# Routing, experts and final sum in one block, with the routing's normalization one sequence ahead

**Profile.** How to read it: one execution, slowest core, us unless ns; L and a number is a source line. 1 busy time by engine, 2 the same in 40 slices (tenths; PEclk the granted TensorE clock), 3 DMA queues, 4 the chain that set the end, 5 groups by cost and what they waited for, 6 DMA issues and landing times. The chain is left out here.

```text
span 3318.0 us, 57789 instructions
## 1 busy us (share of the span) xinstructions
PE 2656.5 (80%) x17422; PEld 1236.4 (37%) x17429; DVE 2287.1 (69%) x4399; ACT 1645.4 (50%) x2897; POOL 1256.1 (38%) x1900
## 2 busy tenths in 40 slices
PE   3767755999999999999779999999999994553551
PEld 1333321444444444444224444444444442332330
DVE  5999955777777777778267777777777762664224
ACT  2545531565656565656515656656566564441110
POOL 4354423333434333433133333333333332356562
PEclk8888875999999999999869999999999997776675
DMA  1500001001010011110011011010110100000436
GB/s 53 187 6 13 6 5 59 26 34 46 20 51 32 30 49 35 35 44 16 3 58 40 21 49 38 32 49 22 48 40 21 49 11 7 19 15 10 111 94 169
DMA packets 138047, 137.41 MB, mean 41 GB/s; under 512 B 39611, under 2 KB 104153, under 8 KB 137728
## 3 DMA queue, kind: packets, MB, share of 16 engines
q1 hardware_dynamic: 127488, 122.28, 11.3%
q0 software_dynamic: 10240, 11.25, 1.1%
HBM read 79.44 MB, written 63.05 MB: 43 GB/s over the span
## 5 line engine op out<-in xcount | busy, mean ns | idle before, releaser
L1243 ACT ACTIVATE s_pt<-s_scoreT 128x512 f32<-128x512 f32 x2048 | 1110.9, 596 | 748.6 <-PE s_scoreT L1354 596.1
L997 DVE TENSOR_REDUCE s_mg<-s_score 128x32 f32<-128x1024 f32 x1024 | 1243.2, 1223 | 263.7 <-PE s_score L1316 232.6
L1361 PE MATMUL s_psV<-s_pt,s_v_aug 128*64 128x512 f32 x4096 | 1069.7, 596 | 1.3 <-ACT s_oT L1227 0.9
L1316 PE MATMUL s_score<-s_ka,s_qa 96*64 96x512 bf16 x4096 | 651.1, 394 | 53.5 <-DMA s_qa<-parts_dram 32.4
L1354 PE MATMUL s_scoreT<-s_qa,s_ka 99*64 99x512 bf16 x4096 | 650.9, 384 | 49.4 <-ACT s_pt L1243 38.2
L1354 PEld LDWEIGHTS s_scoreT<-s_qa,s_ka 99*64 99x64 bf16 x4096 | 239.7, 109 | 601.5 <-ACT s_pt L1243 407.2
L898 POOL TENSOR_TENSOR s_mg<-s_mg,s_mx 128x512 f32<-128x512 f32 x64 | 67.0, 1047 | 1012.9 <-DVE s_mx L1004 1012.9
L1361 PEld LDWEIGHTS s_psV<-s_pt,s_v_aug 128*64 128x64 f32 x4096 | 301.0, 136 | 174.3 <-ACT s_oT L1227 22.2
L1316 PEld LDWEIGHTS s_score<-s_ka,s_qa 96*64 96x64 bf16 x4096 | 246.6, 111 | 269.3 <-DVE s_mg L997 70.9
L1611 POOL DMA_INDIRECT slot_x<-s_rows,s_slot_b x128 | 126.5, 988 | 124.2 <-DVE s_slot_b L1719 84.9
L891 POOL TENSOR_TENSOR s_mg<-s_mg 128x256 f32<-128x256 f32 (+4 forms) x320 | 126.3, 395 | 68.9 <-issue 16.6
(11 more groups left out here) (267 smaller groups left out, 3262.6 us busy)
## 6 DMA issues: line engine op xcount, KB each, us to landing
parts_dram<-s_parts SPq DMA_DIRECT2D x32, 768.0 KB, 3.3
s_ka<-parts_dram SPq DMA_DIRECT2D x128, 96.0 KB
s_qa<-parts_dram SPq DMA_DIRECT2D x128, 96.0 KB
slot_x<-s_empty SPq DMA_DIRECT2D x16, 516.0 KB
s_xe<-slot_x SPq DMA_DIRECT2D x32, 258.0 KB
pair_y<-s_empty SPq DMA_DIRECT2D x16, 512.0 KB
s_ka<-parts_dram SPq DMA_DIRECT2D x128, 64.0 KB
s_qa<-parts_dram SPq DMA_DIRECT2D x128, 64.0 KB
```

The costliest lines, as they stand in the source:

```text
L997: dve.tensor_reduce(mg[s % 2][:, i, :], score[:, i % 2, :, :].rearrange("p b n -> p (b n)").rearrange("p (g n) -> p g n", g=GROUPS), AX.X, ...
L1243: act.activation(pt[:, h, i % 2, :], scoreT[:, h, :], ACT.Exp, scale=SCALE).then_inc(exp_done, 1)
L1316: last = pe.matmul(score[c * TILE:(c + 1) * TILE, i % 2, half, :], qa[r][0:KROWS, h, bass.ts(2 * t + c, TILE)], ka[r][0:KROWS, h, bass.ts( ...
L1361: last = pe.matmul(psV[h * VW:(h + 1) * VW, :], v_aug[p][:, t, h, :], pt[:, h, i % 2, :], start=(t == 0), stop=(t == TPB - 1))
```

**Timings so far.**

| | before |
|---|---|
| time, median of 3 runs (lowest to highest) | 3314.2 us (3312.66 to 3316.63) |
| profiled execution: time / span | 3319.79 us / 3318.0 us |
| TensorE busy | 2656.5 us (80%) |
| VectorE busy | 2287.1 us (69%) |
| ScalarE busy | 1645.4 us (50%) |
| GpSimd busy | 1256.1 us (38%) |
| scatter to slot_x, GpSimd, 128 of them | 126.5 us busy, 988 ns each |
| scatter to pair_y, GpSimd, 128 of them | 124.4 us busy, 972 ns each |

**Task.**

```python
h = h + _L1_attn_ref(...)          # ends with attn_out @ w_out + b_out
xf = layernorm(h).reshape(-1, 128)             # 8192 tokens
scores = sigmoid(xf @ gate_w.T)                # 64 experts
top_scores, top_idx = top_k(scores, 2)
top_scores = top_scores / (top_scores.sum(-1) + 1e-20) * 2.5
pos = ...                                      # rank of the pair within its expert
buf[expert, pos] = xf rows, for pos < 256      # CAP = 256, the rest is dropped
y = (silu(buf @ w1) * (buf @ w3)) @ w2         # for each expert, hidden width 64
routed = sum over k of y[expert, pos] * top_scores
shared = silu(xf @ sw1) * (xf @ sw3) @ sw2
return h + shared + routed
```

**Modification.** The three stages become functions that return their parts for each engine, and one block runs the parts one after the other on each engine. What held stages apart are now semaphores: the sync engine waits for all scatters to slot_x before it loads the experts' rows, and for all scatters to pair_y before it loads pairs. The four PSUM tensors of two banks are shared: psX and psH of the experts lie in psT and psA, psY in psC and in the one that holds logits and ranks. The first four experts' pairs of weights are loaded before that wait, at the start of the block. ScalarE runs a one-column Sigmoid before the experts.

In the routing, the residual, statistics, scale and normalization of sequence f + 1 stand in step f, and the staging and the projection are two sequences ahead. The rings of rows and slots have 4 places (before 3). b_out is added by TensorE into psA, and GpSimd's additions to H_tok are gone. psC is computed before psA. The order within a step of each engine is in the diff.

```diff
-    ROUNDS = 3
+    ROUNDS = 4
 # GpSimd
-                for f in range(BATCH):
-                    pool.tensor_tensor(H_tok[:, bass.ts(f, TPB), :], H_tok[:, bass.ts(f, TPB), :],
-                                       b_out[:, :].rearrange("p (o c) -> p o c", o=1).broadcast_to([P, TPB, D]),
-                                       ALU.add).then_inc(biased, 1)
 # VectorE
-                def step(f, b):
-                    if f is not None:
-                        front_residual(f)
-                    if b is not None:
-                        route_clamp(b)
-                    if f is not None:
-                        front_scale(f)
-                    if b is not None:
-                        route_scores(b)
-                        route_choose(b)
-                    if f is not None:
-                        front_shared(f)
-                    if b is not None:
-                        route_slots(b)
-                    if f is not None:
-                        front_out(f)
+        def step(f, b):
+            ahead = f is not None and f < BATCH - 1
+            if b is not None:
+                route_clamp(b)
+            if ahead:
+                front_residual(f + 1)
+            if b is not None:
+                route_scores(b)
+                route_choose(b)
+            if ahead:
+                front_scale(f + 1)
+            if f is not None:
+                front_shared(f)
+            if b is not None:
+                route_slots(b)
+            if f is not None:
+                front_out(f)
+
+        front_residual(0)
+        front_scale(0)
+        side_by_side(step)
 # ScalarE
+        def step(f, b):
+            if f is not None:
+                act.wait_ge(xf_turned, f + 1)
+                act.activation(xfT[:, :], psT[:, :], ACT.Copy).then_inc(xf_copied, 1)
+            if b is not None:
+                act.wait_ge(clamped, b + 1)
+                act.activation(score[:, :, :], score[:, :, :], ACT.Exp, scale=-1.0).then_inc(gate_exp, 1)
+            if f is not None:
+                if f < BATCH - 1:
+                    spread(f + 1)
+                act.wait_ge(shared_in, f + 1)
+                act.activation(sg[:, :], psA[:, :], ACT.Sigmoid).then_inc(shared_sig, 1)
+                if f < BATCH - 2:
+                    copy_a(f + 2)
+                if f < BATCH - 1:
+                    normalize(f + 1)
+                if f < BATCH - 3:
+                    stage(f + 3)
+                if f < BATCH - 1:
+                    double(f + 1)
 # TensorE
+        def project(f):
+            pe.wait_ge(a_copied, f + 1)
+            for h in range(2):
+                pe.matmul(psA[:, bass.ts(h, HALF)], ident[:, :],
+                          b_out[:, :].rearrange("p (o c) -> p o c", o=1).broadcast_to([P, HALF // D, D]),
+                          start=True, stop=False)
+            for j in range(TPB):
+                last = pe.matmul(psA[:, bass.ts(j, D)], aT[:, bass.ts(j, P)], w_out[:, :], start=False,
+                                 stop=j % (HALF // D) == HALF // D - 1)
+            last.then_inc(projected, 1)
...
+        def step(f, b):
+            if f is not None:
+                pe.wait_ge(xf_ready, f + 1)
+                if f > 0:
+                    pe.wait_ge(out_done, f)
+                turn(psT, rows[f % ROUNDS][0][:, :, 0:D]).then_inc(xf_turned, 1)
+                pe.wait_ge(xf_copied, f + 1)
+                wide(psC, w_s3[:, :], xfT)
+                if f < BATCH - 1:
+                    pe.wait_ge(summed_up, f + 2)
+                wide(psA, w_s1[:, :], xfT).then_inc(shared_in, 1)
+                if f > 0:
+                    pe.wait_ge(clamped, f)
+                by_token(ps_logits, xfT, w_gate[:, :], EXPERTS).then_inc(logits, 1)
+                if f < BATCH - 2:
+                    turn_a(f + 2)
+            if b is not None:
+                rank(b)
+            if f is not None:
+                pe.wait_ge(shared_g, f + 1)
+                if f < BATCH - 2:
+                    pe.wait_ge(a_copied, f + 3)
+                by_token(psT, gT, w_s2[:, :], D).then_inc(shared_out, 1)
+                if f < BATCH - 2:
+                    project(f + 2)
+
+        turn_a(0)
+        project(0)
+        turn_a(1)
+        pe.wait_ge(summed_up, 1)
+        project(1)
+        side_by_side(step)
 # experts, sync engine
+        for r in range(RING):
+            load_weights(r, r)
+        slots_filled(sp)
+        for r in range(RING):
+            load_rows(r, r)
```

More of the change, by code:

```diff
@@ L1476 @@
 DROPPED = float(4 * SLOTS_ALL)
-def stage_route(nc, io, H_tok, ACC, ident, weights, slot_x):
-    ROUNDS = 3
-    with ExitStack() as ctx:
[L1485 to L1573, removed]
@@ new lines, in stage_experts, with sbs, sem, each_round @@
+def stage_experts(nc, ctx, banks, io, ident, slot_x, pair_y, slots_filled):
+    RING = 4
+    BANKS = 2
+    SUB = 2 * (CAP // P)
+    def sbs(name, shape, dt=F32):
+        return [ctx.enter_context(nc.sbuf_tensor(f"s4_{name}{r}", shape, dt)) for r in range(RING)]
+    def sem(name):
+        return ctx.enter_context(nc.semaphore("s4_" + name))
+    xe = sbs("xe", [P, SUB, ROW])
+    w1 = sbs("w1", [P, 2, EH])
+    w3 = sbs("w3", [P, 2, EH])
+    w2 = sbs("w2", [2 * EH, D])
+    xeT = sbs("xeT", [P, SUB * P])
+    sg = sbs("sg", [2 * EH, CAP])
+    gT = sbs("gT", [2 * EH, CAP])
+    ye = sbs("ye", [P, SUB, D])
+    bank_pairs = [[b[:, bass.ts(h, HALF)] for h in range(2)] for b in banks[0:2]]
+    psX = bank_pairs[0]
+    psH = [b.rearrange("p (k c) -> p k c", k=2) for b in bank_pairs[1]]
+    psY = [b[:, :].rearrange("p (e c) -> p e c", e=2) for b in banks[2:4]]
+    loaded = [sem(f"loaded{r}") for r in range(RING)]
+    turned = sem("turned")
+    copied = sem("copied")
+    hidden = sem("hidden")
+    sig = sem("sig")
+    gated = sem("gated")
+    out_ready = sem("out_ready")
+    y_ready = sem("y_ready")
+    stored = [sem(f"stored{r}") for r in range(RING)]
+    N_LOAD = 4
+    ROUNDS = EXPERTS // 2 // RING
+    row = "(u p) c -> p u c"
+    GROUPS = [range(g * BANKS, (g + 1) * BANKS) for g in range(RING // BANKS)]
+    def each_round(eng, work):
+        work(0, True)
+        for i in range(1, ROUNDS):
+            work(i, False)
+    def on_sync(sp):
+        def load_rows(r, n):
+            sp.dma_start(xe[r][:, :, :], slot_x[bass.ts(n, 2 * CAP), :].rearrange(row, p=P)).then_inc(loaded[r], 16)
+        def load_weights(r, n):
+            sp.dma_start(w1[r][:, :, :], io["w1"][bass.ts(n, 2), :, :].rearrange("e c h -> c e h")).then_inc(loaded[r], 16)
+            sp.dma_start(w3[r][:, :, :], io["w3"][bass.ts(n, 2), :, :].rearrange("e c h -> c e h")).then_inc(loaded[r], 16)
+            sp.dma_start(w2[r][:, :], io["w2"][bass.ts(n, 2), :, :].rearrange("e h c -> (e h) c")).then_inc(loaded[r], 16)
+        for r in range(RING):
[3 more added lines that the diff above has]
+            load_rows(r, r)
+        for i in range(ROUNDS - 1):
+            for r in range(RING):
+                n = i * RING + r
+                sp.wait_ge(stored[r], (i + 1) * (16 * SUB))
+                load_rows(r, n + RING)
+                load_weights(r, n + RING)
+    def on_gpsimd(pool):
+        for i in range(ROUNDS):
+            for r in range(RING):
+                pool.wait_ge(loaded[r], (i + 1) * (16 * N_LOAD))
+                pool.wait_ge(y_ready, i * RING + r + 1)
+                for u in range(SUB):
+                    pool.indirect_dma_start(
+                        out=pair_y, out_offset=bass.IndirectOffsetOnAxis(ap=xe[r][:, u, D:ROW].bitcast(I32), axis=0),
+                        in_=ye[r][:, u, :], in_offset=None,
+                        bounds_check=SLOTS_ALL - 1, oob_is_err=False).then_inc(stored[r], 16)
+    def on_tensor(pe):
+        def work(i, first):
+            for group in GROUPS:
+                for r in group:
+                    pe.wait_ge(loaded[r], (i + 1) * (16 * N_LOAD))
+                    for u in range(SUB):
+                        last = pe.transpose(psX[r % BANKS][:, bass.ts(u, P)], xe[r][:, u, 0:D], ident[:, :])
+                    last.then_inc(turned, 1)
+                for r in group:
+                    pe.wait_ge(copied, i * RING + r + 1)
+                    for k, w in enumerate((w1, w3)):
+                        for e in range(2):
+                            last = pe.matmul(psH[r % BANKS][e * EH:(e + 1) * EH, k, :], w[r][:, e, :],
+                                             xeT[r][:, bass.ts(e, CAP)], start=True, stop=True)
+                    last.then_inc(hidden, 1)
+                for r in group:
+                    pe.wait_ge(gated, i * RING + r + 1)
+                    if not (first and r < BANKS):
+                        pe.wait_ge(y_ready, i * RING + (r - BANKS + 1))
+                    for u in range(SUB):
+                        e, t = u // 2, u % 2
+                        last = pe.matmul(psY[r % BANKS][:, e, bass.ts(t, D)], gT[r][e * EH:(e + 1) * EH, bass.ts(t, P)],
```

(266 more changed lines are left out.)

413 lines of the change are left out of this document (261 added, 152 removed).

**After the run.** Run time went down by 1.2%.

| | before | after |
|---|---|---|
| median of 4 runs each, same chip | 3315.4 us (3312.7 to 3323.1) | 3276.6 us (3275.2 to 3277.8) |
| ratio, 95% interval | | 0.9879 (0.9862 to 0.9897) |
| profiled execution: time / span | 3319.8 / 3318.0 us | 3277.7 / 3275.9 us |
| GpSimd busy | 1256.1 us | 1236.4 us |
| granted TensorE clock, mean of the span | 0.891 | 0.899 |

The account below looks back on a forecast made before the run. The prediction took the routing to be limited in turns by a sequence's chain and GpSimd's scatters, with GpSimd's 23.5 us setting the pace after the change. Terms 24 + 5 + 3 + 1 = 33 us gave 3281 us, range 3270 to 3293.

Parts of the forecast that it names:

- GpSimd sets the pace at 23.5 us: Middle of the routing: six intervals between sequences' first scatters fall from 27.5 to GpSimd's 23.5 us, 24 us gained.
- VectorE's step was forecast: Routing: with the 6.36 us wait for the sigmoid gone, a step of VectorE comes to about 21 us.
- The first scatter 5 us earlier: Start of the routing: the first scatter comes 5 us earlier, net of the bias matmuls in the prologue.
- the bias matmuls: TensorE, two wide matmuls per sequence, like a 3.78 us group: hidden in steady steps, on the path in the prologue.
- those additions: Routing: GpSimd's eight bias additions were taken to be off the path.
- Hand-overs to the experts and to the final sum, 3 + 1 us: Stage ends: early weights and no block boundary save 3 us before the experts; 1 us saved before the final sum.
- The experts' pace untouched: Experts' stage: its own pace is not touched by the change.
- The rival: Routing loop: bias matmuls and new waits lengthen it; at 29 us a step about 3322 us; chance of slower 0.02.

**Why the prediction was right, and where a term was mis-sized.**

The kernel went from 3315.4 to 3276.6 us. The main cause of the gain is that the routing of a sequence no longer waits for its own normalization. Before, one sequence was a chain through VectorE, ScalarE and TensorE of about 27.5 us, in which VectorE idled 6.4 us for the sigmoid and GpSimd 7 us for the slots. Now VectorE's step takes 20.6 us and GpSimd's scatters, 23.1 to 24.2 us a sequence, are what lasts longest. The seven intervals fell from 188.4 to 165.2 us. With the routing of before put into the new block they were 188.4 us again, and that kernel was only 6 to 7 us faster than before. TensorE's granted clock in the middle of the routing rose as well, from 0.75 to 0.92: its transposes and wide matmuls between the normalization and the sigmoid took 7.6 us of a step before and 4.7 after. That is 2.9 of the 6.4 us that VectorE waited. But the new order is enough without it, by an estimate from the trace after: in a steady step the sigmoid is done 3.0 us before VectorE uses it (at 2942.78, against 2945.79), so 2.9 us more on TensorE would still hold nothing up. No run tried the new order at the old clock. What the ring of 4 places and the new order of psC and psA give by themselves was not tried.

- **GpSimd sets the pace at 23.5 us, worth 24 us over the middle of the routing: right.** It measured 23.3 us. VectorE's step was forecast as about 21 us and took 20.6. With half of the scatters left out the interval fell to those 20.6 us, which shows that GpSimd is the limit of the interval now. The forecast rested on one pair of sequences of the old trace, the last, in which slots already waited: 23.5 us apart.
- **The first scatter 5 us earlier: mis-sized, it came 10.2 us earlier (69.2 to 58.9 us after the start).** The sequence that fills the pipeline has the same chain, and it was not added up. From the product with the first sigmoid (2827.45 before, 2824.33 after) to the first scatter, the time fell from 35.1 to 26.9 us, 8.2 of the 10.2. The other 2.1 lie ahead of it, although TensorE now has the bias matmuls to do there, before the first step. These were feared too much. With the bias added on GpSimd in the new routing the first scatter came 56.8 us after the start, so the new order alone gave 12.3 us, and moving the bias to TensorE took back 2.1 us net in that trace.
- **What made the bias matmuls cheap.** In the stretch of the first projection the granted clock averages 0.57 with the bias matmuls and 0.51 without, in the next 11 us 0.84 and 0.69; the projection behind the matmuls ran at 2.4 GHz (1.95 us), the one without them at 1.2 GHz (3.78 us). In the kernel before, TensorE worked only 0.92 of the 11 us that follow its first projection, the clock was 0.50, and the shared expert's first matmuls began at the lower level. Second, GpSimd's additions had a price on VectorE: two operations on 128x8 elements took 0.9 and 1.74 us beside them and 0.17 us each without them, 2.3 us in the chain of the first sequence. The forecast had called those additions free.
- **Hand-overs to the experts and to the final sum, 3 + 1 us: mis-sized, they gave 5.0 + 2.4 us.** Without the block boundary the experts' load is issued 2.3 us after the start of the last scatter instead of 4.1, and with weights already there TensorE starts 2.9 us after it instead of 4.2. A third part was left out of the forecast: from TensorE's start to the first scatter of results it now takes 7.4 us instead of 9.3. In the two other kernels with early weights in one block (the routing of before, and the bias on GpSimd) it took 8.5 and 8.65 us. So 0.7 to 0.8 us come from the second pair of experts, which had also waited for its weights. The other 1.1 to 1.2 us are the clock: the first pair's 16 matmuls into the hidden layer took 2.45 us at a granted clock of 0.79, and 3.68 us at 0.50 to 0.52 in those two. Nothing in the change aims at that, and one trace does not show whether it comes again; without it the hand-over to the experts gives 3.8 us (36.8 to 33.0). With three blocks and the old order of loads the hand-overs took 36.9 and 4.6 us again (before 36.8 and 4.6), and the kernel 3284.6 us.
- **The experts' pace untouched: right,** 179.8 and 180.5 us.
- **The rival, that the bias matmuls and new waits lengthen the loop between TensorE, ScalarE and VectorE to 29 us a step: it did not happen.** Steps are 20.6 us, and the new routing with the bias on GpSimd has the same ratio to before as with the bias on TensorE (0.9875 against 0.9879, with overlapping intervals).

All mis-sized terms erred to the same side: 33 us were forecast and 38.8 measured, 3276.6 us against 3281.

The Trainium skill, page "Perfetto Trace Analysis", section "DMA Instruction — SWDGE (GPSIMD)", says that the profile ends such an instruction when its descriptors are written and not when data has moved. This trace agrees: a scatter shows as 0.97 us, its median time to landing is 2.2 us, and the load behind the last one is issued 2.3 us after that scatter's start. As the load waits for all scatters to have landed, that part of the hand-over stays.

**What to carry to other kernels.**

Before shortening a chain, look for the one place in the trace where its consumer already runs without waiting. The pace there (23.5 us here) is the floor, and the gain is the distance to it times the number of intervals, plus what the first sequence gains on its way through, which has the full chain in it. Stage boundaries are a small extra: two of them with early loads gave 6 to 7 us here with the old routing. After this change the next thing to cut is the number of GpSimd's scatters (half of them were worth 37.6 us), or the 3 us before each sequence's first, which was not tried.

**What the runs showed of the hardware that was not expected.**

- An addition of 128x1024 on GpSimd (2.3 us each, 18.5 us for eight) stretched two small VectorE operations: the scaled mean, a product of two SBUF inputs of 128x8, took 1.74 instead of 0.17 us, in all three kernels that have the additions. The Trainium skill, page "SBUF — State Buffer", section "Who interferes with whom", says that a VectorE instruction with two SBUF inputs contends with a GpSimd instruction that reads SBUF, and calls the shared ports an exclusive lock. The trace agrees: the 1.57 us added fit within one addition of 2.3 us, and the statistics, with one SBUF input and 1.64 us for eight tiles, were not stretched. The other operation, the variance plus a constant, has one SBUF input as well and yet took 0.9 instead of 0.17 us; why was not tried.
- More work on TensorE in the prologue cost less than its length: 3.67 us of bias matmuls shortened the projection behind them by 1.83 us, which ran at 2.4 GHz instead of 1.2. The second sequence's were alike: 3.36 us of bias matmuls, and a projection of 1.95 us instead of 3.75.
- Between GpSimd's iotas for a sequence and its first scatter lie 2.7 us of idle time or more after a row of scatters (2.7 to 3.7 us in the kernel after), even when rows and slots are long ready (3013.40 to 3016.39), in every sequence but the first. Where it comes from was not tried.
- The code ahead of the routing is the same in all six kernels, and its end moved from 2790.5 to 2799.8 us between their profiled executions. Differences of a few us are therefore read stage by stage, from the start of the routing.
